# A decoder layer with gathered experts: an own instruction order for the last turn and the tail

## What was changed

Turns 0 to 6 keep their order. In place of turns 7, 8 and 9 stands a list written out for each engine. In it, the rows of tile 6's first two groups are multiplied on TensorE before the last attention output of tile 7 instead of behind its projections, and all groups of tiles 6 and 7 follow one another. VectorE commits the experts of tile 7 for heads 0 to 5 after the dot products of tile 6's group 6, not after those of group 7. For tile 7, VectorE builds the diagonal blocks itself, behind the weights (`blocks_here`), where ScalarE did. The last group of tile 7 is cut into parts of five, three and two rows. And in all turns each gather waits for its own slot, not each fifth one for five. The diff is cut: the changes of `(t, k)` into `(*group(t, k))` in the old turn and parts of the three lists are left out.

```diff
--- before
+++ after
+LAST_PARTS = ((0, 5), (5, 8), (8, 10))
...
@@ gpsimd @@
                     for i in range(TOPK):
                         slot = (g % 2) * TOPK + i
-                        if i % HALF == 0:
-                            pool.wait_ge(rows_used, t * NE + (g * TOPK + i + HALF))
-                            pool.sem_inc(passed_pool, 1)
+                        pool.wait_ge(rows_used, t * NE + (g * TOPK + i + 1))
...
@@ scalar @@
-            def gelu(t, k):
-                u, g = group(t, k)
+            def gelu(u, g):
...
+            def gelu_part(part):
+                first, end = LAST_PARTS[part]
+                act.wait_ge(dots, TILES * EH + part)
+                act.activation(glu[:, NE - TOPK + first:NE - TOPK + end], hdot[:, NE - TOPK + first:NE - TOPK + end],
+                               ACT.Gelu).then_inc(gelu_done, 1)
...
-            for t in range(TILES + 2):
+            for t in range(TILES - 1):
                 turn_of(t)
+            last = TILES - 1
...
+            exponential(last, 13)
+            blocks(last - 2, 7, 1)
+            copy_transposes(last, 13)
+            exponential(last, 14)
+            gelu(last - 1, 0)
+            change_tile(last)
+            blocks(last - 1, 0, 0)
+            blocks(last - 1, 0, 1)
+            copy_transposes(last, 14)
+            exponential(last, 15)
+            gelu(last - 1, 1)
+            blocks(last - 1, 1, 0)
+            blocks(last - 1, 1, 1)
+            copy_transposes(last, 15)
+            copy_reciprocals(last, 1)
+            keep_residual(last)
+            turned_expert_input(last)
+            gelu(last - 1, 2)
+            blocks(last - 1, 2, 0)
+            blocks(last - 1, 2, 1)
+            expert_scores(last)
+            gelu(last - 1, 3)
+            blocks(last - 1, 3, 0)
+            blocks(last - 1, 3, 1)
+            gelu(last - 1, 4)
+            blocks(last - 1, 4, 0)
+            blocks(last - 1, 4, 1)
...
+            gelu(last, 5)
+            gelu(last, 6)
+            gelu_part(0)
+            gelu_part(1)
+            gelu_part(2)
+            change_tile(last + 2)
@@ vector @@
+            def blocks_here(first, end):
+                dve.drain()
+                for j in range(first, end):
+                    ins = dve.tensor_scalar(rows[:, j % RING, 0:P], ident[:], wgt[:, j:j + 1], None, ALU.mult)
+                ins.then_inc(diag_ready, 1)
+
+            def dots_part(part):
+                first, end = LAST_PARTS[part]
+                for j in range(NE - TOPK + first, NE - TOPK + end):
+                    ins = dot(TILES - 1, j)
+                if end < TOPK:
+                    ins.then_inc(dots, 1)
+
+            def weights_part(part):
+                dve.wait_ge(gelu_done, TILES * EH + part)
+                first, end = LAST_PARTS[part]
+                span = slice(NE - TOPK + first, NE - TOPK + end)
+                dve.tensor_tensor(wgt[:, span], glu[:, span], pk[:, EH - 1, first:end], ALU.mult).then_inc(wgt_ready, 1)
...
-            for t in range(TILES + 2):
+            for t in range(TILES - 1):
                 turn_of(t)
+            last = TILES - 1
+            steps, last_steps = choose(last - 1), choose(last)
+            weights(last - 2, 2)
+            next(steps, None)
+            next(steps, None)
+            maximum(last, 1)
...
+            normalise_heads(last, 0)
+            dots_half(last - 2, 7, 0)
+            maximum(last, 11)
+            weights(last - 2, 6)
+            next(steps, None)
+            next(steps, None)
+            commit_experts(last - 1, 0)
+            next(steps, None)
+            dots_half(last - 2, 7, 1)
+            commit_experts(last - 1, 1)
+            weights(last - 2, 7)
+            maximum(last, 12)
+            maximum(last, 13)
+            maximum(last, 14)
+            commit(last - 1)
+            dots_half(last - 1, 0, 0)
+            dots_half(last - 1, 0, 1)
+            weights(last - 1, 0)
+            maximum(last, 15)
+            dots_half(last - 1, 1, 0)
+            dots_half(last - 1, 1, 1)
+            weights(last - 1, 1)
+            dots_half(last - 1, 2, 0)
+            reciprocals(last, 1)
+            normalise_heads(last, 1)
+            dots_half(last - 1, 2, 1)
+            expert_input(last)
+            weights(last - 1, 2)
+            dots_half(last - 1, 3, 0)
+            dots_half(last - 1, 3, 1)
+            expert_queries(last)
+            next(last_steps, None)
+            next(last_steps, None)
+            weights(last - 1, 3)
+            next(last_steps, None)
+            next(last_steps, None)
+            next(last_steps, None)
+            dots_half(last - 1, 4, 0)
+            dots_half(last - 1, 4, 1)
+            dots_half(last - 1, 5, 0)
+            weights(last - 1, 4)
+            next(last_steps, None)
+            next(last_steps, None)
+            next(last_steps, None)
+            dots_half(last - 1, 5, 1)
+            weights(last - 1, 5)
+            next(last_steps, None)
+            next(last_steps, None)
+            next(last_steps, None)
+            dots_half(last - 1, 6, 0)
+            next(last_steps, None)
+            dots_half(last - 1, 6, 1)
+            next(last_steps, None)
+            weights(last - 1, 6)
+            next(last_steps, None)
+            commit_experts(last, 0)
+            dots_half(last - 1, 7, 0)
+            dots_half(last - 1, 7, 1)
+            next(last_steps, None)
+            weights(last - 1, 7)
+            commit(last)
+            commit_experts(last, 1)
+            dots_half(last, 0, 0)
+            dots_half(last, 0, 1)
+            weights(last, 0)
+            blocks_here(0, 5)
+            blocks_here(5, 10)
+            dots_half(last, 1, 0)
+            dots_half(last, 1, 1)
+            weights(last, 1)
+            blocks_here(10, 15)
+            blocks_here(15, 20)
...
+            blocks_here(60, 65)
+            blocks_here(65, 70)
+            dots_part(0)
+            weights_part(0)
+            blocks_here(70, 75)
+            dots_part(1)
+            weights_part(1)
+            blocks_here(75, 78)
+            dots_part(2)
+            weights_part(2)
+            blocks_here(78, 80)
@@ tensor @@
+            def rows_part(part):
+                pe.wait_ge(diag_ready, TILES * EH * 2 - 1 + part)
+                first, end = LAST_PARTS[part]
+                for j in range(NE - TOPK + first, NE - TOPK + end):
+                    pe.matmul(expert_sum, rows[:, j % RING, 0:P], rows[:, j % RING, D:2 * D], start=False,
+                              stop=(j == NE - 1), skip_group_check=True).then_inc(rows_used, 1)
...
-            for t in range(TILES + 2):
+            for t in range(TILES - 1):
                 turn_of(t)
+            last = TILES - 1
...
+            transposes(last, 14)
+            expert_rows(last - 2, 7, 1)
+            scores(last, 15)
+            expert_rows(last - 1, 0, 0)
+            transposes(last, 15)
+            expert_rows(last - 1, 0, 1)
+            expert_rows(last - 1, 1, 0)
+            expert_rows(last - 1, 1, 1)
+            reciprocals(last, 1)
+            values(last, 7)
+            attended(last, 1)
+            turn_expert_input(last)
+            expert_queries(last)
+            sum_bank(last + 1)
+            expert_rows(last - 1, 2, 0)
+            expert_scores(last)
+            expert_rows(last - 1, 2, 1)
+            expert_rows(last - 1, 3, 0)
+            expert_rows(last - 1, 3, 1)
...
+            expert_rows(last, 6, 0)
+            expert_rows(last, 6, 1)
+            rows_part(0)
+            rows_part(1)
+            rows_part(2)
```

More of the change, by code:

```diff
@@ L440, in gelu, with blocks @@
                                    ACT.Gelu).then_inc(gelu_done, 1)
-            def blocks(t, k, half):
-                u, g = group(t, k)
+            def blocks(u, g, half):
                 if real(u):
@@ L487, in turn_of @@
             def turn_of(t):
-                blocks(t, 0, 0)
+                blocks(*group(t, 0), 0)
                 copy_transposes(t, 0)
@@ L491, in turn_of @@
                 turned_input(t + 1)
-                blocks(t, 0, 1)
-                gelu(t, 1)
+                blocks(*group(t, 0), 1)
+                gelu(*group(t, 1))
                 copy_transposes(t, 1)
@@ L496, in turn_of @@
                 exponential(t, 2)
-                blocks(t, 1, 0)
+                blocks(*group(t, 1), 0)
                 copy_transposes(t, 2)
-                blocks(t, 1, 1)
+                blocks(*group(t, 1), 1)
                 exponential(t, 3)
-                gelu(t, 2)
+                gelu(*group(t, 2))
                 copy_transposes(t, 3)
                 exponential(t, 4)
-                blocks(t, 2, 0)
+                blocks(*group(t, 2), 0)
                 copy_transposes(t, 4)
@@ L507, in turn_of @@
                 exponential(t, 5)
-                blocks(t, 2, 1)
+                blocks(*group(t, 2), 1)
```

(322 more changed lines are left out.)

15 lines of the change are left out of this document (7 added, 8 removed).

## What the kernel has to compute

```
q = (x @ Wq + bq).reshape(B, S, N_HEADS, D_QUERY)            # 8 heads
s1, s2 = scores of the two halves of q against K1, K2         # 64 keys each
v1, i1 = top_k(s1, 10); v2, i2 = top_k(s2, 10)
vals, best = top_k(all 100 sums v1 + v2, 10)                  # 10 experts for each head
expert_idx = i1 * 64 + i2 of the best sums
w_down, w_up = W_down[expert_idx], W_up[expert_idx]           # 80 rows of each table per token
h = gelu(einsum('bsd,bshkd->bshk', x, w_down)) * softmax(vals)
x = x + einsum('bshk,bshkd->bsd', h, w_up)
```

## Baseline

| | |
|---|---|
| time, median of 3 runs | 1482.46 us (1480.57 to 1483.85) |
| profiled execution, own time | 1478.58 us |
| its span in the profile | 1476.6 us |
| TensorE busy (matmuls) | 1222.3 us, 83% |
| VectorE busy | 971.1 us, 66% |
| ScalarE busy | 727.3 us, 49% |
| GpSimd busy | 642.4 us, 44% |
| the 640 gathers (L308) | 635.8 us, mean 993 ns |

### One profiled run, no edit

How to read it: one execution, slowest core, us unless ns; L and a number is a source line. 1 busy time by engine, 2 the same in 40 slices (tenths; PEclk the granted TensorE clock), 3 DMA queues, 4 the chain that set the end, 5 groups by cost and what they waited for, 6 DMA issues and landing times.

```text
span 1476.6 us, 22895 instructions
## 1 busy us (share of the span) xinstructions
PE 1222.3 (83%) x7630; PEld 895.3 (61%) x7630; DVE 971.1 (66%) x3955; ACT 727.3 (49%) x1386; POOL 642.4 (44%) x658
## 2 busy tenths in 40 slices
PE   4996888988789999999999989999999797744355
PEld 3552564674567677667866776777678574533244
DVE  5653233447876987797698769877986874475332
ACT  1223124433454765576477647765765575322212
POOL 1000000000164654575365646565654665476774
PEclk9998999998999999999999999999999999977777
DMA  9012010000164665565465645565654665475664
GB/s 354 41 37 82 0 47 0 1 12 8 30 177 136 174 193 147 160 189 157 126 178 156 171 136 167 157 184 142 171 149 138 179 178 152 122 199 157 189 199 138
DMA packets 68288, 196.88 MB, mean 133 GB/s; under 512 B 12273, under 2 KB 23889, under 8 KB 67538
## 3 DMA queue, kind: packets, MB, share of 16 engines
q0 software_dynamic: 51536, 169.06, 40.0%
q1 hardware_dynamic: 15362, 22.23, 4.3%
q10 hardware_dynamic: 1280, 4.20, 1.1%
HBM read 189.15 MB, written 2.10 MB: 130 GB/s over the span
## 4 chain that ended last, share of the span: by engine, by line
PE 42%; DVE 23%; POOL 11%; issue 9%; DMA 6%; ACT 6%; DVEq 2%; SPq 0%; POOLq 0%; ACTq 0%
PE ps L1074 16%; POOL region L308 10%; PE ps L1363 7%; DMA region<-in_table,experts 6%; DVE nmx L851 5%; DVE region L709 4%; PE ps L1103 4%; PE ps L1322 4%; PE ps L1097 3%; PE ps L1344 2%; ACT T L479 2%; DVEq L598 1%; DVE topi L901 1%; DVE T L893 1%; PE ps L1411 1%
## 5 line engine op out<-in xcount | busy, mean ns | idle before, releaser
L308 POOL DMA_INDIRECT region<-in_table,experts x640 | 635.8, 993 | 718.2 <-issue 472.8
L1363 PE MATMUL ps<-region 128*128 128x256 f32 x1280 | 331.9, 412 | 98.0 <-ACT region L448 98.0
L1363 PEld LDWEIGHTS ps<-region 128*128 128x128 f32 x1280 | 257.6, 207 | 181.1 <-ACT region L448 110.2
L709 DVE CUSTOM_DVE_ANT_0 region<-region,xc 128x256 f32<-128x256 f32 x640 | 240.3, 423 | 116.2 <-DMA region<-in_table,experts 112.6
L851 DVE TENSOR_REDUCE nmx<-ps 128x1 f32<-128x1024 f32 x128 | 156.5, 1223 | 100.8 <-PE ps L1322 97.9
L448 ACT ACTIVATE region<-ident,hdot 128x128 f32<-128x128 f32 x640 | 197.8, 389 | 20.4 <-DVE hdot L719 20.3
L485 ACT ACTIVATE T<-ps 128x1024 f32<-128x1024 f32 x128 | 130.2, 1018 | 137.5 <-PE ps L1103 137.3
L1103 PE MATMUL ps<-ident,T 128*128 128x128 f32 x1088 | 149.6, 283 | 45.1 <-ACT T L479 45.0
L1103 PEld LDWEIGHTS ps<-ident,T 128*128 128x128 f32 x1088 | 120.9, 144 | 103.1 <-ACT T L479 64.6
L479 ACT ACTIVATE T<-ps,nmx 128x1024 f32<-128x1024 f32 x128 | 142.5, 1113 | 75.3 <-DVE nmx L851 74.5
L1322 PE MATMUL ps<-kT,T 64*128 64x512 f32 x256 | 147.7, 658 | 30.5 <-ACT T L479 21.4
(11 more groups left out here) (198 smaller groups left out, 1576.0 us busy)
## 6 DMA issues: line engine op xcount, KB each, us to landing
region<-in_table,experts POOLq DMA_INDIRECT x640, 3.7
qT_swap<-T ACTq DMA_DIRECT2D x16, 256.0 KB, 3.4
w2ox<-in_ctx SPq DMA_DIRECT2D x1, 2048.0 KB, 14.0
region<-in_Wff SPq DMA_DIRECT2D x1, 2048.0 KB, 11.8
vecs<-in_vecs POOLq DMA_DIRECT2D x1, 1152.0 KB, 8.1
T<-in_x SPq DMA_DIRECT2D x1, 1024.0 KB, 5.8
region<-in_WkT SPq DMA_DIRECT2D x1, 1024.0 KB, 8.3
T<-in_Wk SPq DMA_DIRECT2D x1, 1024.0 KB, 10.2
```

Source lines behind the costliest of these rows:

```text
L308: pool.indirect_dma_start(rows[:, slot, :], None, a["table"], bass.IndirectOffsetOnAxis(experts[:, g * TOPK + i:g * TOPK + i + 1], 0)).the ...
L709: ins = dve.tensor_tensor_reduce(rows[:, slot, 0:D], rows[:, slot, 0:D], xc[:], 1.0, 0.0, ALU.mult, ALU.add, hdot[:, j:j + 1])
L1363: pe.matmul(expert_sum, rows[:, slot, 0:P], rows[:, slot, D:2 * D], start=False, stop=(j == NE - 1), skip_group_check=True).then_inc(rows_ ...
```

## On the chip

Change in run time: -2.5%.

| | before | after |
|---|---|---|
| median | 1482.35 us (4 runs) | 1444.0 us (4 runs, 1441.37 to 1448.99) |
| ratio, 95% interval | | 0.9746, 0.9717 to 0.9774 |
| profiled execution, own time / span | 1478.58 / 1476.6 us | 1441.37 / 1439.6 us |

A forecast was written before the change was run, and what follows sets the result against it. GpSimd's gathers were taken to bound the time where the change acts. Terms of 11 + 7 + 3 + 6 + 5.5 = 32.5 us taken off gave about 1450 us, range 1438 to 1464 us.

The forecast's parts named there:

- What bounds the end: Tiles 6 and 7: GpSimd's 160 gathers bound the time, needing about 210 of 236 us without a stall.
- The wait of 12.61 us: Gather 31 of tile 6: its rows now stand ahead of the attention projections; about 11 us taken off.
- The wait of 7.86 us: Tile 7's first gather: its commit now stands behind 70 rows' dots, not 80; 7 us taken off.
- the choice, 68 us long: VectorE's choice before tile 7's commit: still has its steps in it, starts only some microseconds earlier.
- The commit of tile 6: Among the heads, where it still stands late: gains perhaps 3 of its 8.47 us.
- The finer waits: A wait of 3.22 us and smaller ones at every fifth slot go: 6 us together.
- Turns 0 to 6 should stay, TensorE being nearly full there.: Turns 0 to 6: no change in time expected, because TensorE is nearly full.
- the order was taken to cost nothing where it isn't better: New order of the last turns: the forecast's sum holds only gains, with no cost for the order.
- The cut last group: End of tile 7: ten products in 6.31 us become two behind the last landing, 5 to 6 us off.
- The blocks off the path: Tile 7's diagonal blocks on VectorE: off the path, as VectorE idles between landings.
- the strongest way that was named to a slower kernel: GpSimd's 160 gathers: own waits adding 0.3 us each, 48 us, would end near 1498 us; slower given 0.03.

## Review

### Why the prediction was right in its sum, and wrong in some of its terms

**The cause.** The 38 us come from waits that kept GpSimd from issuing gathers, and from a shorter end. In the two profiles, the last 160 gathers give 25.5 us of it, the stretch from tile 0's first gather to tile 5's first 6.7 us, the one behind the last issue 5.8 us and the one from tile 5's first gather to tile 6's first 1.4 us; ahead of the gathers the profile after is 2.5 us longer. Two parts of the change have about the same weight: the new order, with the cut last group but the old waits, took 1466.4 us, the old order with a wait for each slot 1467.0 us, and both together 1444.0 us, of 1482.4 us before. The work that moved from one engine to another, tile 7's blocks from ScalarE to VectorE, shows no gain: with ScalarE building them the kernel took 1443.9 us, and the uncertainty of such a difference is about 5 us.

**What bounds the end: right.** The prediction put 160 gathers at 1.32 us, 210 us, as what is left without stalls. From tile 6's first gather to tile 7's last the kernel took 236.1 us before and 210.6 us after. The Trainium skill (Perfetto Trace Analysis, What "DMA-bound" means) tells a bound on the engine that issues DMAs, where its track is solid with them, from one on the DMA engines themselves. The trace agrees with the first: in the last 60 gathers before the change GpSimd spent 0.94 to 1.2 us on each and 0.30 us between, while the DMA engines were busy 69% of the time.

**The wait of 12.61 us for rows that TensorE multiplied behind the attention projections, 11 us taken off: right.** With the rows of tile 6's second group, on which this gather hangs, put back behind the attention output, the same gather waited 9.12 us and the time rose by 8 to 11 us: the stall was paid and not caught up.

**The wait of 7.86 us for tile 7's commit, 7 us taken off: right in kind.** It is gone; the commit is done 3.5 us before GpSimd issues the gather. With the commit put back behind the dots of all 80 rows, 7.93 us of wait returned in the profile, but the time rose by only 2 to 4 us, uncertain by about 5, so the size isn't settled. The prediction took the choice, 68 us long, to stay long and start only some microseconds earlier. It did start 7.5 us earlier, but with the same steps it took 45 us. With the commit put back behind all 80 rows it took 55 us, so some 10 of the 23 us come from the ten dots that no longer stand ahead of the commit; the rest isn't separated.

**The commit of tile 6, 3 us taken off: mis-sized, at 1.4 us.** The stretch from tile 5's first gather to tile 6's first went from 136.4 to 135.0 us. At tile 6's first gather the wait of 8.47 us for the commit became one of 4.83 us that the profile puts to TensorE's rows, with another of 5.17 us for such rows five gathers earlier. The commit itself ends 1.0 us before that gather, as it did before the change, so it came 1.4 us earlier and still holds the gather, beside the rows.

**The finer waits, 6 us: the term that was mis-sized, at 20 to 22 us in the new order and 15 to 17 us in the old.** Two steps behind it failed. The first: "Turns 0 to 6 should stay, TensorE being nearly full there." From tile 0's first gather to tile 5's first the kernel took 690.1 us before, 683.4 after, 690.4 with the old waits alone put back, and 682.6 with the new waits alone. In all six kernels with a wait for each slot this stretch took 682.5 to 685.1 us, so the difference isn't from run to run. The chain of waits of a middle turn shows why. First the kernel before from 951 to 1089 us, then the old order with the new waits from 945 to 1082 us (shares by engine and line):

```profile
by line: issue 11.0%; POOL region L308 10.6%; PE ps L1074 9.2%; DVE region L709 7.5%; DVE nmx L851 6.9%; DMA region<-in_table,experts 5.4%; PE ps L1363 4.7%; PE ps L1103 4.2%; PE ps L1322 4.0%; PE ps L1344 2.8%; PE ps L1097 2.7%; ACT T L479
```
```profile
by line: PE ps L1073 11.9%; PE ps L1362 11.3%; PE ps L1102 9.0%; PE ps L1321 8.6%; DVE region L708 7.3%; DVE nmx L850 6.1%; ACT T L478 4.4%; PE ps L1343 4.2%; PE ps L1096 3.9%; ACT L478 3.7%; PE ps L1387 2.7%; DVE T L892 2.3%; DVE topi L900
```

Before, GpSimd's issues (10.6%), their landings (5.4%) and most of the gaps ("issue", 11.0%: time in which an engine waited for nothing that the profile shows) lay on the chain of a turn in which TensorE was busy for 129.1 of 137.7 us. With a wait for each slot GpSimd and its landings left it, TensorE was busy for 129.3 us, and the turn took 136.6. In the new order with the old waits they were back, with 9.9%, 5.4% and 11.0% from 955 to 1093 us. The next two rows are one turn of the kernel before and of the old order with the new waits: length, then busy time of PE, PEld (TensorE's weight load), DVE, ACT and POOL, then granted clock, DMA share and GB/s. The clock is 1.00 in both, so it isn't the cause.

```profile
951.25:1088.97 137.72, 129.12 (x898) 97.78 (x894) 111.07 (x475) 89.18 (x169) 79.74 (x80) 1.00 0.56 159
```
```profile
945.15:1081.73 136.58, 129.27 (x901) 98.16 (x902) 110.53 (x475) 89.85 (x170) 79.19 (x80) 1.00 0.56 160
```

The second: the order was taken to cost nothing where it isn't better. With the old waits, the stretch that holds turn 7's first part took 142.9 us in the new order, 6.5 more than in the old; the waits for each slot gave 7.9 us there, and another 8.9 in the 160 gathers behind it. These are single profiled executions; over the other seven kernels the stretch took 134.9 to 136.7 us.

**The cut last group, 5.5 us: right.** Behind the last issue stand 9.3 us instead of 15.1; with the group whole it was 15.4 us, and the time rose by 5 to 6 us.

**The blocks off the path, and no cost of 160 waits on GpSimd: right.** The gap between two gathers is 0.30 us with one wait for each as with one for five, so the strongest way that was named to a slower kernel, 0.3 us more for each gather, didn't come.

In sum, the terms for the two long waits and the end held. The finer waits brought over 14 us more than taken off; the new order's own 6.5 us in turn 7, and about half of the 3 us of tile 6's commit, took part of that back. That the sum came within 6 us of the 38 measured is in part luck: errors of opposite sign met.

### What to carry to other kernels

Where a late stage hangs on one engine that issues work, add up its bare pace, and every wait above it is a term to take off. Put each wait in its stage. The Trainium skill (Perfetto Trace Analysis, Optimization Strategy) has you look for the gaps of the engine in question within the timestamps of the regime of interest. Here this found the long waits: 12.61 and 7.86 us became 0.30.

A full engine is no proof that nothing else counts: TensorE was busy for 94% of a turn, and a finer wait on GpSimd, busy for 58%, still shortened it by 1.1 us. Where the consumer frees buffers one by one, as TensorE does here, try waiting for them one by one. Judge a new order and a finer wait together, since an order written for one granularity (here the new turn 7) can be worse under another.
